# The gain of attention folded into the output weights, the residual sum moved to VectorE, and GpSimd's first norm split

**Profile.** How to read it: one execution, slowest core, us unless ns; L and a number is a source line. 1 busy time by engine, 2 the same in 40 slices (tenths; PEclk the granted TensorE clock), 3 DMA queues, 4 the chain that set the end, 5 groups by cost and what they waited for, 6 DMA issues and landing times. The chain is left out here.

```text
span 1405.3 us, 34821 instructions
## 1 busy us (share of the span) xinstructions
PE 1141.5 (81%) x11182; PEld 786.1 (56%) x11339; DVE 1034.2 (74%) x2314; ACT 930.7 (66%) x1905; POOL 721.6 (51%) x914
## 2 busy tenths in 40 slices
PE   0569998997999899799989979999951799999940
PEld 0346665665766566576656657666641455655630
DVE  1379898998999899899989989999954333333336
ACT  0268887887888788788878878888730455555530
POOL 4335227457646746764674576455355445455430
PEclk7589999999999999999999999999985899999985
DMA  5346444545454454545445455554541362222237
GB/s 158 106 135 151 138 105 136 159 120 160 121 148 124 137 159 131 150 123 149 120 137 159 118 147 122 144 125 136 128 140 33 79 191 71 73 69 73 69 115 270
DMA packets 211040, 180.22 MB, mean 128 GB/s; under 512 B 147376, under 2 KB 181040, under 8 KB 209968
## 3 DMA queue, kind: packets, MB, share of 16 engines
q1 hardware_dynamic: 202192, 160.07, 41.5%
q0 software_dynamic: 8672, 17.92, 3.7%
HBM read 95.81 MB, written 82.12 MB: 127 GB/s over the span
## 5 line engine op out<-in xcount | busy, mean ns | idle before, releaser
L769 ACT ACTIVATE ee<-ps,f 128x512 f32<-128x512 f32 x512 | 353.8, 691 | 115.5 <-remote 64.7
L1284 DVE TENSOR_TENSOR aw<-dq,ks 128x520 f32<-128x520 int32 x512 | 421.3, 823 | 2.7 <-DMA ks<-k_scratch 2.7
L1274 DVE SCALAR_TENSOR_TENSOR dq<-ps,ee 128x512 int32<-128x512 f32 x512 | 349.7, 683 | 57.9 <-PE ps L973 55.4
L981 PE MATMUL ps<-ident,aw 128*128 128x128 f32 x2048 | 318.4, 279 | 25.6 <-ACT att L777 12.9
L981 PEld LDWEIGHTS ps<-ident,aw 128*128 128x128 f32 x2048 | 240.7, 142 | 173.8 <-DVE aw L1284 67.0
L777 ACT ACTIVATE att<-ps 128x512 f32<-128x512 f32 x512 | 309.4, 605 | 19.7 <-PE ps L981 19.4
L973 PE MATMUL ps<-cn,ptt 128*128 128x512 bf16 x512 | 196.9, 385 | 25.6 <-issue 12.4
L607 POOL COPY kn<-kn 128x256 f32<-128x256 f32 x64 | 25.4, 397 | 343.6 <-DVE kn L1264 338.6
L699 POOL DMA_INDIRECT y_scratch<-aw,idu x135 | 129.2, 957 | 130.0 <-ACT aw L860 128.8
L576 POOL DMA_INDIRECT slot_scratch<-hrow,spotu x128 | 146.6, 1145 | 44.7 <-issue 33.6
L1436 DVE TENSOR_TENSOR aw<-ee,ps 128x256 f32<-128x256 f32 x135 | 56.8, 421 | 136.5 <-ACT ee L847 135.5
(11 more groups left out here) (174 smaller groups left out, 1676.4 us busy)
## 6 DMA issues: line engine op xcount, KB each, us to landing
k_scratch<-kn SPq DMA_DIRECT2D x64, 512.0 KB, 3.4
ka<-e_scratch SPq DMA_DIRECT2D x64, 512.0 KB, 3.5
ks<-k_scratch SPq DMA_DIRECT2D x128, 130.0 KB, 3.6
e_scratch<-kr SPq DMA_DIRECT2D x128, 126.0 KB, 3.8
dl<-slot_scratch SPq DMA_DIRECT2D x135, 65.0 KB, 1.8
att<-y_scratch SPq DMA_DIRECT2D x16, 512.0 KB, 5.2
xc<-in_x SPq DMA_DIRECT2D x8, 512.0 KB, 5.1
h_scratch<-hx SPq DMA_DIRECT2D x16, 256.0 KB, 4.3
```

The source lines that it names most:

```text
L769: act.activation(ee[:, T % ERING, :], ps_p[T % 2][:, :], ACT.Relu, scale=f27[:, i % 2, r, h:h + 1]).then_inc(s_e, 1)
L981: last = nc.tensor.transpose(bank[:, j * P:j * P + P], aw[:, T % RING, o:o + P], ident[:, :])
L1274: nc.vector.scalar_tensor_tensor(dq[:, T % DRING, o:o + 512], ps_n[T % 2][:, :], SCALE, ee[:, T % ERING, :], ALU.mult, ALU.add).then_inc(s ...
L1284: nc.vector.tensor_tensor(aw[:, T % RING, :].rearrange("p (g k) -> p g k", k=8), dq[:, T % DRING, :].rearrange("p (g k) -> p g k", k=8), r ...
```

**Starting point.**

- median of three runs: 1406.3 us
- the profiled execution, its time and its span: 1407.14 us, 1405.3 us
- TensorE matmul busy: 1141.5 us (81%)
- VectorE busy: 1034.2 us (74%)
- ScalarE busy: 930.7 us (66%)
- GpSimd busy: 721.6 us (51%)
- GpSimd's sum x + hn, 128 x 512, 16 times: 1.271 us each
- VectorE's product hn, 128 x 512 out of PSUM, 16 times: 0.69 us each
- VectorE's wait for that sum after the last tile, at 1041.05 us: 2.98 us

**Task.**

```python
h = layernorm(x) * (1 + ca) + sa
x = x + ga * (gather_conv(h) @ out_w.T)     # gather_conv: 32 taps per token and head
h = layernorm(x) * (1 + cb) + sb
x = x + gb * experts(h)                     # top 2 of 8
```

**Patch.** The row `ga` is loaded for both sequences of a pair onto all partitions (`gab`, two transfers per pair), and GpSimd multiplies the output weights by it once per pair into a new tile `owg`, in residue 4. `outputs` uses `owg`; VectorE, in the place of the product by `ga`, adds x to the bank and writes `xo` itself. GpSimd no longer has `new_x`. The second half of GpSimd's first norm moves from the end of residue 1 to just behind `ends` of residue 2. `hn` is gone, and `mod` has a tile of its own.

```diff
@@ SyncE
+            def gains_in(i):
+                if i:
+                    sp.wait_ge(s_ow, i)
+                for b in range(2):
+                    sp.dma_start(gab[:, b, :], bass.AP(modscr, (2 * i + b) * 6 * C + 2 * C, [[0, P], [1, C]])).then_inc(s_ga, 16)
...
-                    if r == 2 and i + 1 < PAIRS:
-                        h_out(i + 1)
+                    if r == 2:
+                        gains_in(i)
+                        if i + 1 < PAIRS:
+                            h_out(i + 1)
@@ GpSimd
-            def new_x(i, n):
-
-                pool.wait_ge(s_hn, 2 * i + n + 1)
+            def out_weights(i):
+
+                pool.wait_ge(s_ga, 32 * (i + 1))
                 if i:
-                    pool.wait_ge(s_kept, 16 * i)
-                part = slice(n * (RES // 2) * C, (n + 1) * (RES // 2) * C)
-                pool.tensor_tensor(xo[:, :, :].rearrange("p r c -> p (r c)")[:, part], xc[:, i % 3, part],
-                                   hn[:, :, :].rearrange("p r c -> p (r c)")[:, part], ALU.add).then_inc(s_xo, 1)
+                    pool.wait_ge(s_sd, SIDE["out", i - 1, 1] + 1)
+                pool.tensor_tensor(owg[:, :, :].rearrange("p (b g) c -> p b g c", b=2), ow[:, :, :].rearrange("p (b g) c -> p b g c", b=2),
+                                   rows(gab[:, 0, :], [[C, 2], [0, HALF], [1, C]]), ALU.mult).then_inc(s_ow, 1)
...
                     ends(R)
+                    if r == 2 and more:
+                        first_norm(i + 1, 1)
...
-                    if r == 1 and i:
-                        new_x(last, 1)
...
-                    if r == 7:
-                        new_x(i, 0)
-                        if i:
-                            scattered(last, 3, R * HEADS)
+                    if r == 4:
+                        out_weights(i)
+                    if r == 7 and i:
+                        scattered(last, 3, R * HEADS)
...
                     if r == 1 and more:
                         first_norm(i + 1, 0)
-                        first_norm(i + 1, 1)
@@ TensorE
             def outputs(i, n):
                 pe.wait_ge(s_yy, RES * i + 4 * n + 4)
+                if n == 0:
+                    pe.wait_ge(s_ow, i + 1)
...
-                                                    ow[:, HALF * b + g, :], start=(g == 0), stop=(g == HALF - 1))
+                                                    owg[:, HALF * b + g, :], start=(g == 0), stop=(g == HALF - 1))
@@ VectorE
-            def scaled(i, n):
+            def new_x(i, n):
 
                 dve.wait_ge(s_sd, SIDE["out", i, n] + 1)
-                dve.wait_ge(s_modld, 32 * (i + 1))
                 if i:
-                    dve.wait_ge(s_xo, 2 * i + n - 1)
-                else:
-                    dve.wait_ge(s_modst, 16)
-                nc.vector.tensor_tensor(hn[:, 4 * n:4 * n + 4, :], side[:, :].rearrange("p (r c) -> p r c", c=C),
-                                        rows(mb[:, 2, :], [[0, 4], [1, C]]), ALU.mult).then_inc(s_hn, 1)
+                    dve.wait_ge(s_kept, 16 * i)
+                nc.vector.tensor_tensor(xo[:, 4 * n:4 * n + 4, :].rearrange("p r c -> p (r c)"), side[:, :],
+                                        xc[:, i % 3, 4 * n * C:4 * n * C + 4 * C], ALU.add).then_inc(s_xo, 1)
```

More of the change, by code:

```diff
@@ L180, in build @@
         yt = sb("yt", [P, RES, HALF * P])
-        hn = sb("hn", [P, RES, C])
-        mod = hn[0:B, 0:6, :].rearrange("p a c -> p (a c)")
+        mod = sb("mod", [B, 6 * C])[:, :]
+        gab = sb("gab", [P, 2, C])
+        owg = sb("owg", [P, 2 * HALF, C])
         hrow = sb("hrow", [P, TOP, RES, ROW])
@@ L264, in build @@
                                              sem("y_product"), sem("y_copied"))
-        s_hn, s_xo, s_gc, s_sc = sem("out_scaled"), sem("x_new"), sem("h2_ready"), sem("scores_read")
+        s_ga, s_ow, s_xo, s_gc, s_sc = sem("gains_loaded"), sem("out_weights_scaled"), sem("x_new"), sem("h2_ready"), sem("scores_read")
         s_oh, s_gd, s_tg, s_gate = (sem("choice_masks"), sem("score_gap"), sem("gap_tanh"),
@@ L347, in modulation_in @@
                     sp.wait_ge(s_gc, i)
-                    sp.wait_ge(s_hn, 2 * i)
                 for b in range(2):
                     sp.dma_start(mb[HP * b:HP * b + HP, :, :].rearrange("p a c -> p (a c)"), row[b]).then_inc(s_modld, 16)
+            def gains_in(i):
[3 more added lines that the diff above has]
+                    sp.dma_start(gab[:, b, :], bass.AP(modscr, (2 * i + b) * 6 * C + 2 * C, [[0, P], [1, C]])).then_inc(s_ga, 16)
             def first_modulation_in(i):
@@ L680, in _ @@
                 scattered(i - 1, r, NT)
-            new_x(i, 1)
             polished(1, i)
@@ L902, in aside @@
                     elif old[0] == "out":
-                        pe.wait_ge(s_hn, 2 * old[1] + old[2] + 1)
+                        pe.wait_ge(s_xo, 2 * old[1] + old[2] + 1)
                     elif old[0] == "gate":
@@ L1361, in _ @@
                     if (r, h) == (1, 0):
-                        scaled(last, 1)
+                        new_x(last, 1)
                     if (r, h) == (1, 3):
@@ L1379, in _ @@
                 if (r, h) == (6, 2):
-                    scaled(i, 0)
+                    new_x(i, 0)
                 if (r, h) == (7, 5):
@@ L1383, in _ @@
             i = PAIRS - 1
-            scaled(i, 1)
+            new_x(i, 1)
             second_spread(i, 1)
```

**After the run.** Run time went down by 1.9%.

The kernel takes 1380.1 us after the change (median; 1377.7 to 1381.1) against 1406.2 us before: a ratio of 0.981, interval [0.980, 0.982], 26.1 us less. The profiled execution's span is 1376.6 us against 1405.3 us, and the mean granted clock of TensorE is 0.959 against 0.927.

What follows compares the result with a forecast made beforehand. In the tile stage TensorE and VectorE were taken as nearly full, interrupted by GpSimd's order of work. 18 + 7 + 3 - 6 = 22 us off 1406.2 us gave 1384 us, range 1372 to 1397.

Steps and rivals of the forecast that it cites:

- main step: Tile stage, residue 2: second norm half behind the end terms fills about 3.0 us of TensorE's stop; 6 x 3.0 = 18 us.
- the term for the clock: Behind the stop in six pairs: a shorter stop may keep TensorE's clock; half the loss counted back, 6 x 1.2 = 7 us.
- The end of the tile stage: After the last tile VectorE no longer waits 2.98 us for GpSimd's sum: 3 us.
- GpSimd's sum of residue 1: Residue 1: removing this sum counts for nothing, since GpSimd idles for a bias behind it anyway.
- the weights' product in residue 4: Residue 4: GpSimd's new product of the output weights falls into GpSimd's slack; no cost counted.
- The 6 us allowed for the moved half: Behind the stop: moved half runs beside a VectorE that resumes earlier with little room; 6 us set against the gain.
- The rival: VectorE sets the pace, later norm delays h's store and loads; near 1407 us; chances 0.06 within 0.3%, 0.03 slower.

Runs made afterwards that it cites:

- gain folded alone: The changed kernel with both halves of the first norm back at the end of residue 1; 1405.5 us, ratio 0.9988 to the kernel before.
- norm split alone: The kernel before with the second half of GpSimd's first norm moved behind the end terms of residue 2, sum with x still on GpSimd; 1384.1 us, ratio 0.984.

**Why the prediction was right.**

The change was forecast at 1384 us (1372 to 1397), faster by 22 us; it measured 1380.1 us, faster by 26.1 us. Its main step was right, two small steps were wrong and nearly cancel, and the term for the clock was too small, as far as one pair shows.

**The main cause is that GpSimd sets the end terms of residue 2 earlier.** Before, GpSimd ran both halves of the next pair's first norm and only then set the end terms that TensorE turns, while TensorE stood for 5.04 us; the two operations of the second half, 3.0 us together, could go behind them. With that one call moved and nothing else changed the kernel took 1384.1 us, 22.1 of the 26.1 us, and the end terms came 3.0 us earlier in the pair. In the full change TensorE's stop is 1.24 us.

**The clock: right in kind, but worth 1.0 us in one kernel and 1.9 us in another.** Behind the 5 us stop TensorE worked at a granted 0.53 for 5 us, near the lower of its two levels, and 1.2 us per pair were counted as coming back. With the stop as long as before but filled with work that nobody reads, the clock stayed at 1.00 and the pair became 1.0 us shorter (122.96 to 121.98 us), the whole kernel 3.6 us. The first work behind the stop got 2.1 us shorter (2.4 in place of 4.5 us), yet only 1.0 us was left over the pair; TensorE stood 1.24 us for ScalarE soon after. With the moved call alone the clock was worth more. There it held in five of the six pairs and fell once, to a granted 0.66, behind the same stop of 2.48 us; that pair took 120.75 us in place of 118.87 us, 1.9 us more. So it gained 2.2 us on the kernel before, where its neighbours gained 4.1 us: nearly half of what the moved call gave came with the clock.

**The end of the tile stage: right.** 3 us were counted for VectorE no longer waiting for GpSimd's last sum. With the gain folded alone, the time from the last turning of the end terms to the end of the span fell by 2.8 us, from 375.4 to 372.6 us.

**Wrong: that GpSimd's sum of residue 1 counts for nothing because GpSimd waits for a bias behind it.** The bias comes from VectorE, and VectorE itself waited for the sum, 1.6 us in each of five pairs. With the gain folded alone, and so the sum on VectorE, the copy of that bias came 12.2 us after the pair's power operation in place of 13.9 us. A wait behind an operation was taken for slack without asking what the awaited engine was waiting for.

**Wrong: that the weights' product in residue 4 falls into slack.** It falls into GpSimd's slack, but not into VectorE's: the weighting of one tile beside it took 1.66 us in place of 0.69 us, and residue 4 grew by 0.96 us (16.79 against 15.83 us). With the product cut to one column of 128 in seven of the eight pairs, the gains of the other columns being left out, it took 0.69 us again and the pair was 0.84 us shorter. The Trainium skill has the rule for this on the page "SBUF — State Buffer", section "Who interferes with whom": a VectorE instruction with two inputs in SBUF contends with a GpSimd instruction that reads SBUF, and what they contend for is an exclusive lock. This trace agrees: the weighting began at 491.55 us, 0.18 us behind the product, and ended at 493.21 us, 0.56 us after the product's end at 492.65 us, so most of its 0.69 us of work was done behind the product. In the last pair the weighting began first, at 953.94 us, and kept its 0.68 us, while the product that began at 954.04 us took 1.70 us in place of 1.28 us. VectorE's other operation per tile, which reads one input from PSUM, kept its median of 0.68 us with the whole product and with one column of it.

These two errors nearly cancel: with the gain folded alone, without the moved half of the norm, the kernel took 1405.5 us, 0.7 us less than before. Per pair the whole change adds up to 3.0 us (norm, ahead of the end terms) + 1.4 us (earlier bias, 23.86 to 22.46 us) + 1.1 us (with the norm split, behind the end terms, 96.09 to 95.01 us: the clock's gain less what the moved half costs there) - 1.2 us (behind the end terms, 95.01 to 96.20 us, of which the product is 0.84 us and the rest is not traced) = 4.3 us. The two parts of the change, each measured alone, gave 22.1 + 0.7 = 22.8 us. In the full change the clock held in all six pairs behind stops of 1.24 us, where with the norm split alone it had fallen in one; that pair took 118.67 us in place of 120.75 us in the profiled executions. What else makes up the 26.1 us is open. That the two errors cancel so nearly is luck: neither was in the forecast.

**The 6 us allowed for the moved half running beside a busier VectorE: about the right size, as far as one pair shows.** With the norm split alone the part of the pair behind the end terms became 1.1 us shorter, but there the clock held. In the one pair where it fell, as it did in all six pairs before the change, that part took 96.89 us against 96.09 us: 0.8 us longer, an estimate of 4.8 us in six pairs. With 1.9 us for the clock in five pairs the split alone then adds up to 18 + 9.5 - 4.8 = 22.7 us, against 22.1 us measured; the forecast's own terms for it, 18 + 7 - 6, were 19 us. By these figures the forecast fell short in the clock's term, not by the allowance.

The rival, that VectorE sets the pace and that the later norm holds up the stores of h, did not come about: VectorE's busy time was nearly the same (1034.2 and 1034.9 us), its waits for TensorE's counts fell from 55.4 to 38.7 us, and its one wait for loaded biases stayed, 2.7 and 2.3 us.

**What to carry to other kernels.**

Where one engine works through a list in program order, look in its timeline for what stands between its last input and the one operation that another engine waits for; moving 3 us of unrelated work behind that operation gave most of this change's gain, 22.1 of 26.1 us. Before calling a wait slack, follow it one step further: the engine that is waited for may be waiting for the very work that is judged free. And an operation that fits into its own engine's idle time can still have a price for a busy engine beside it, here 0.97 us of VectorE's time for 1.28 us of GpSimd's: compare the duration of the busy engine's operation with and without it. When a gain is judged from one repetition of a loop, look at the others too: the pair that ran 1.9 us longer than its neighbours showed what the clock was worth.

**What was not expected of the hardware.**

A stop of TensorE of 4.1 us (gain folded alone) or 5.0 us (before) was followed by work at the lower clock, the turning of the end terms taking 1.12 and 1.11 us in place of 0.66 us; behind six stops of 1.24 us it took 0.66 us. With the norm split alone, stops of 2.48 and 2.49 us went both ways: the turning took 0.66 us behind four of them and 1.11 us behind one, at a granted 0.66 over 5 us. Full clock after a stop was worth 1.0 us per pair in the kernel before, though the first work behind it got 2.1 us shorter, and 1.9 us in that one pair. And 1.28 us of GpSimd cost VectorE 0.97 us in one instruction, of the 1.10 us in which the two ran side by side.
